# GroupNorm attention: small vectors loaded as rows and turned by TensorE, weight parts and the first image's parts taken from PSUM banks and raw x, the second image normalised by half chunks

## What was changed

- The small vectors (gn_w, gn_b, the qkv and proj biases) are loaded as 24 rows of 128 values by six DMAs; TensorE turns them, and VectorE copies them out once, before the moments.
- The scale of the normalised x has a stage of tops of its own, worked out between the moments; the tops of the V weights come during the normalisation, and those of q, k and proj weights share a stage.
- ScalarE takes the HI part of image 0's x straight from the raw x with slope and shift; VectorE writes the scaled x to other tiles (`head_y`), and GpSimd takes three of the four LO parts, VectorE the fourth.
- The turned weight blocks go through four banks of SC; ScalarE takes HI and VectorE LO straight from the bank.
- proj_w is loaded in the head and its four blocks are turned there, no longer in the loop of image 1.
- Image 1's moments and its normalisation are done by half chunks of 512 columns, in steps 1 to 37 of image 0.

```diff
-STAT_STEPS = [2, 4, 6, 8]
-MEAN_STEP = 11
-VAR_STEP = 15
-RSQRT_STEP = 16
-NORM_STEPS = [18, 20, 22, 24]
-PARTS_STEPS = [20, 22, 24, 28]
+STAT_STEPS = [1, 3, 4, 6, 7, 8, 10, 11]
+MEAN_STEP = 15
+VAR_STEP = 19
+RSQRT_STEPS = [20, 21, 22]
+SLOPE_STEP = 23
+NORM_STEPS = [25, 27, 29, 30, 32, 34, 35, 37]
...
-HEAD_FILLERS = (w_items("v", range(8, 12)) + v_items(0, 0, 4) + w_items("qk", (4, 0)) + v_items(0, 4, 5)
-                + w_items("qk", (5, 1)) + v_items(0, 5, 6) + w_items("qk", (6, 2)) + v_items(0, 6, 7)
-                + w_items("qk", (7, 3)) + v_items(0, 7, 8) + qk_items(0, 0) + qk_items(0, 1)[:1])
+V_BLOCKS = w_items("v", range(8, 12))
+QK_BLOCKS = w_items("qk", (4, 0, 5, 1, 6, 2, 7, 3))
+P_BLOCKS = w_items("p", range(12, 16))
+V0, QK00 = v_items(0, 0, 8), qk_items(0, 0)
+HEAD_FILLERS = (V_BLOCKS + V0[0:4] + QK_BLOCKS[0:2] + V0[4:5] + QK_BLOCKS[2:4] + V0[5:6] + QK_BLOCKS[4:6]
+                + V0[6:7] + QK_BLOCKS[6:8] + V0[7:8] + QK00[0:1] + P_BLOCKS[0:1] + QK00[1:2] + P_BLOCKS[1:2]
+                + QK00[2:3] + P_BLOCKS[2:3] + QK00[3:4] + P_BLOCKS[3:4] + qk_items(0, 1)[:1])
...
-    spread(qk_items(1, 1) + qk_items(1, 2), 0, [3, 2, 3, 2, 3, 2, 3, 3])
-    + spread(w_items("p", range(12, 16)), 21, [1])
-    + spread(qk_items(1, 3), 25, [2, 3, 2, 2])
+    spread(qk_items(1, 1) + qk_items(1, 2) + qk_items(1, 3), 0, [3, 3, 3, 3, 3, 3, 3, 2, 3, 3, 3, 2])
...
+def head_bank(F):
+    if FILLERS[F][0] == "w":
+        return "SC", W_BEFORE[F] % 4
+    return "FB" if QKV_BEFORE[F] % 2 == 0 else "TO", 0
...
-        yf = sb("yf", [P, HALF], F32)
+        yf = sb("yf", [P, 2, HALF], F32)
...
-        wpn = xc[:].rearrange("p k t -> p (k t)")[:, 0:4 * C].rearrange("p (m c) -> p m c", c=C)
+        wpn = PTD[:].rearrange("p a b c t -> p (a b c t)").bitcast(F32)[:, 0:4 * C] \
+            .rearrange("p (m c) -> p m c", c=C)
+        bq, bp = vecs[:, 0:12], vecs[:, 12:16]
+        gwb = vecs[:, 16:24].rearrange("p (k c) -> p k c", k=2)
...
+        lent = at_flat[:, 4 * T:8 * T].bitcast(F32).rearrange("p (k t) -> p k t", t=T)
+        head_y = [Pr[:, 0, :], Pr[:, 1, :], lent[:, 0, :], lent[:, 1, :]]
...
+            sp.dma_start(wpn, proj_w.rearrange("(m p) c -> p m c", p=P)).then_inc(wp_loaded, 16)
...
-                if n == WP_LOAD_STEP:
-                    for kc in range(KC):
-                        sp.wait_ge(xn_done[kc], 2)
-                    sp.dma_start(wpn, proj_w.rearrange("(m p) c -> p m c", p=P)).then_inc(wp_loaded, 16)
...
+                    if n % 3 == 0 and item in (("v", 0, 0, 0), ("v", 1, 0, 0), ("v", 1, 4, 0), ("qk", 1, 0, 0)):
+                        pe.wait_ge(xn_done[kc], 1 if b == 0 else 2 if item == ("v", 1, 0, 0) else 3)
...
+            pe.wait_ge(vecs_loaded, 6 * 16)
+            nc.tensor.transpose(VECS_TURNED, vec_rows[:], id32[0:24, 0:24]).then_inc(vecs_turned, 1)
+            tops_to_row(IN_TOPS)
+            tops_to_all(IN_TOPS)
...
-                wait(pe, y_done, F - 1)
+                wait(pe, y_done, user_of_bank_ahead(F) + 1)
                 if item == ("v", 0, 0, 0):
-                    pe.wait_ge(filler_out, 4)
+                    pe.wait_ge(y_done, 4)
                 if item[0] == "qk" and item[3] == 0:
-                    pe.wait_ge(filler_out, QKV_BEFORE[NUMBER["w", "qk", item[2], 0]] + 1)
-                filler(item, bank=HEAD_BANKS[F % 2])
-                if F == V_TOPS_AFTER:
+                    pe.wait_ge(y_done, NUMBER["w", "qk", item[2], 0] + 1)
+                filler(item, bank=head_bank_of(F))
+                if F == 3:
                     tops_to_row(V_TOPS)
                     tops_to_all(V_TOPS)
-                if F == QK_TOPS_AFTER:
-                    tops_to_row(QK_TOPS)
-                if F == QK_TOPS_AFTER + 1:
-                    tops_to_all(QK_TOPS)
+                if F == W_TOPS_AFTER:
+                    tops_to_row(W_TOPS)
+                if F == W_TOPS_AFTER + 1:
+                    tops_to_all(W_TOPS)
+            pe.wait_ge(y_done, NUMBER["w", "p", 15, 0] + 1)
...
-            for part, vec in enumerate((gn_w, gn_b)):
-                act.dma_start(gwb[:, part, :], vec.rearrange("(m p) -> p m", p=P), allow_slow_non_contiguous=True) \
-                    .then_inc(gn_loaded, 16)
-            b_rows = qkv_b.rearrange("(q a k r) -> a k r q", a=2, k=3, r=D)
-            for kind in (2, 1, 0):
-                for a in range(2):
-                    act.dma_start(bq[a * D:(a + 1) * D, kind * 4:kind * 4 + 4], b_rows[a, kind],
-                                  allow_slow_non_contiguous=True).then_inc(bias_loaded, 16)
-            act.dma_start(bp[:], proj_b.rearrange("(m p) -> p m", p=P), allow_slow_non_contiguous=True) \
-                .then_inc(bias_loaded, 16)
+            rows = vec_rows[:].rearrange("p (a r) -> p a r", a=2)
+            act.dma_start(vec_rows[16:20, :], gn_w.rearrange("(m p) -> m p", p=P)).then_inc(vecs_loaded, 16)
+            act.dma_start(vec_rows[20:24, :], gn_b.rearrange("(m p) -> m p", p=P)).then_inc(vecs_loaded, 16)
+            b_rows = qkv_b.rearrange("(q a k r) -> k q a r", a=2, k=3, r=D)
+            for kind in range(3):
+                act.dma_start(rows[kind * 4:kind * 4 + 4], b_rows[kind]).then_inc(vecs_loaded, 16)
+            act.dma_start(vec_rows[12:16, :], proj_b.rearrange("(m p) -> m p", p=P)).then_inc(vecs_loaded, 16)
             def w_sums(kind):
                 act.wait_ge(w_loaded[kind], 32)
                 for m in range(kind * 4, kind * 4 + 4):
-                    ins = nc.scalar.activation(unused[:, m, :], wn[:, wn_at(m), :], ACT.Abs,
+                    ins = nc.scalar.activation(unused[m], wn[:, wn_at(m), :], ACT.Abs,
                                                accum_out=row_sum[:, m:m + 1])
                 ins.then_inc(w_summed, 1)
...
+            def normalised_hi_from_x(kc):
+                act.wait_ge(norm_ready, 1)
+                nc.scalar.activation(XN[:, 0, HI, kc, :], xc[:, kc, :], ACT.Identity, bias=shift[:, kc:kc + 1],
+                                     scale=slope[:, kc:kc + 1]).then_inc(xh_done, 1)
+            def normalised_hi(k):
+                kc, half = k % KC, k // KC
+                cols = slice(half * HALF, (half + 1) * HALF)
+                act.wait_ge(xy_done, KC + k + 1)
+                nc.scalar.activation(XN[:, 1, HI, kc, cols], xc[:, kc, cols], ACT.Copy).then_inc(xh_done, 1)
+            def w_parts_hi(item, bank):
+                _, kind, m, _ = item
+                act.wait_ge(filler_psum, NUMBER[item] + 1)
+                if kind == "v":
+                    act.wait_ge(w_scales_ready, 1)
+                else:
+                    act.wait_ge(w_scales_ready, 2)
+                W, c = w_of(m)
+                k = scale_of(m)
+                nc.scalar.activation(W[:, HI, :, c * P:(c + 1) * P], bank.rearrange("p (k c) -> p k c", c=P),
+                                     ACT.Identity, scale=w_scale[:, k:k + 1]).then_inc(w_hi, 1)
...
+            def vecs_taken():
+                dve.wait_ge(vecs_turned, 1)
+                v.tensor_copy(vecs[:], VECS_TURNED).then_inc(vecs_ready, 1)
+                dve.wait_ge(vecs_ready, 1)
+            def in_tops_ready():
+                chain.later(v.scalar_tensor_tensor(gws[:], gwb, -1.0, gwb, ALU.mult, ALU.max))
+                dve.wait_ge(dve_chain, chain.n)
+                chain(v.scalar_tensor_tensor(gws[:, 0, :], gws[:, 0, :], SPAN, gws[:, 1, :], ALU.mult, ALU.add))
+                v.tensor_reduce(top_in[:, 0:1], gws[:, 0, :], AX.X, ALU.max).then_inc(tops, 1)
...
+            def w_parts_lo(item, bank):
+                _, kind, m, _ = item
+                dve.wait_ge(w_hi, W_BEFORE[NUMBER[item]] + 1)
+                W, c = w_of(m)
+                cols = slice(c * P, (c + 1) * P)
+                k = scale_of(m)
+                v.scalar_tensor_tensor(W[:, LO, :, cols], bank.rearrange("p (k c) -> p k c", c=P),
+                                       w_scale[:, k:k + 1], W[:, HI, :, cols], ALU.mult, ALU.subtract) \
+                    .then_inc(y_done, 1)
+            def half_moments(X, kc, half):
                 dve.wait_ge(xc_loaded[kc], X * 16 + 16)
-                for k in range(2):
-                    chain.later(v.bn_stats(halves[:, kc, 6 * k:6 * k + 6], xc[:, kc, k * HALF:(k + 1) * HALF]))
+                chain.later(v.bn_stats(halves[:, kc, 6 * half:6 * half + 6],
+                                       xc[:, kc, half * HALF:(half + 1) * HALF]))
+            def channel_moments(kc):
...
+            def normalised_from_x(kc):
+                dve.wait_ge(norm_ready, 1)
+                v.tensor_scalar(head_y[kc], xc[:, kc, :], slope[:, kc:kc + 1], shift[:, kc:kc + 1],
+                                ALU.mult, ALU.add).then_inc(xy_done, 1)
...
-                wait(dve, filler_out, QKV_BEFORE[F] - (F < len(HEAD_FILLERS)))
+                wait(dve, filler_out, QKV_BEFORE[F] - 1)
                 y = scaled_result(F)
-                if kind == "w":
```

(226 more changed lines are left out.)

84 lines of the change are left out of this document (28 added, 56 removed).

## The computation

```python
# x (16, 512, 32, 32) f32; qkv_w (1536, 512), proj_w (512, 512); 32 groups, 8 heads of 64 channels
xf = x.reshape(b, c, t)                                   # t = 1024
xg = xf.reshape(b, 32, -1)
xn = (xg - mean(xg)) * rsqrt(var(xg) + 1e-5)              # per group
xn = xn.reshape(b, c, t) * gn_w[:, None] + gn_b[:, None]
qkv = einsum('oc,bct->bot', qkv_w, xn) + qkv_b[:, None]
q, k, v = split(qkv.reshape(b * 8, 192, t), 3, axis=1)
weight = softmax(einsum('bct,bcs->bts', q * s, k * s), axis=-1)   # s = 64 ** -0.25
a = einsum('bts,bcs->bct', weight, v).reshape(b, c, t)
out = xf + einsum('oc,bct->bot', proj_w, a) + proj_b[:, None]
```

## Baseline

| | before |
|---|---|
| median of 3 runs | 503.5 us (502.85 to 503.83) |
| the profiled execution | 503.96 us |
| its span, slowest core | 502.0 us (cores 496.0 to 502.0) |
| PE busy | 433.8 us, 86% |
| DVE busy | 350.9 us, 70% |
| ACT busy | 364.6 us, 73% |
| POOL busy | 342.7 us, 68% |

### One profiled run, no edit

How to read it: one execution, slowest core, us unless ns; L and a number is a source line. 1 busy time by engine, 2 the same in 40 slices (tenths; PEclk the granted TensorE clock), 3 DMA queues, 4 the chain that set the end, 5 groups by cost and what they waited for, 6 DMA issues and landing times.

```text
span 502.0 us, 12776 instructions; the slowest of 8 cores (496.0 to 502.0 us)
## 1 busy us (share of the span) xinstructions
PE 433.8 (86%) x5009; PEld 253.1 (50%) x5009; DVE 350.9 (70%) x687; ACT 364.6 (73%) x539; POOL 342.7 (68%) x304
## 2 busy tenths in 40 slices
PE   0205989887898899999999999999799999999976
PEld 0202444344464455656655566656455565565552
DVE  2456643698778977778786788877677877777622
ACT  1226242688788899898998889889798889878810
POOL 1014475675679998878887787777877767666831
PEclk9999999999899999999999999999899999999999
DMA  7914300196677678998987879789677899999983
GB/s 184 214 21 125 128 0 1 27 149 120 117 127 127 114 123 151 193 169 129 152 134 115 139 141 125 130 147 125 126 114 142 130 170 198 169 211 193 217 188 127
DMA packets 211898, 67.94 MB, mean 135 GB/s; under 512 B 204672, under 2 KB 204672, under 8 KB 211840
## 3 DMA queue, kind: packets, MB, share of 16 engines
q1 hardware_dynamic: 208624, 67.13, 73.8%
q10 hardware_dynamic: 3216, 0.01, 0.5%
HBM read 12.60 MB, written 4.19 MB: 33 GB/s over the span
## 4 chain that ended last, share of the span: by engine, by line
PE 57%; POOL 11%; DVE 10%; DMA 9%; ACT 4%; issue 3%; ACTq 2%; SPq 1%; DVEq 0%; POOLq 0%
PE FB L478 20%; PE SC L510 13%; PE AV L560 13%; PE TO L537 6%; POOL PHL L1104 5%; DMA bp<-in_L_conv_proj_b_dram 4%; DMA out_dram<-xres 3%; PE TO L478 3%; DMA xres<-in_x_dram 2%; DVE nmax L953 2%; ACT Pr L691 2%; ACTq L669 2%; PE TO L570 2%; POOL XN L1079 1%; POOL QK L1099 1%
## 5 line engine op out<-in xcount | busy, mean ns | idle before, releaser
L1104 POOL TENSOR_TENSOR PHL<-Pr,PHL 128x768 f16<-128x768 f32 x128 | 210.0, 1644 | 65.4 <-ACT PHL L702 64.9
L691 ACT ACTIVATE Pr<-SC,nbias,sscale 128x1024 f32<-128x1024 f32 (+1 forms) x154 | 160.4, 1059 | 45.4 <-DVE nbias L954 38.4
L953 DVE TENSOR_REDUCE nmax<-SC 128x1 f32<-128x1024 f32 x102 | 124.5, 1220 | 43.1 <-PE SC L510 41.7
L702 ACT ACTIVATE PHL<-Pr 128x768 f16<-128x768 f32 x128 | 108.1, 844 | 4.1
L510 PE MATMUL SC<-QK 64*128 64x512 f16 x768 | 106.7, 383 | 1.4 <-ACT Pr L691 1.2
L560 PEld LDWEIGHTS AV<-V,PTD 128*128 128x128 f16 x2304 | 87.5, 98 | 31.0 <-DVE on L974 1.6
L560 PE MATMUL AV<-V,PTD 128*128 128x65 f16 (+1 forms) x2304 | 91.3, 194 | 2.6 <-DVE on L974 1.5
L478 PE MATMUL FB<-XN,Wqkv 128*128 128x512 f16 x360 | 90.7, 380 | 1.2 <-DVE yf L942 0.7
L966 DVE TENSOR_TENSOR PTE<-TO,PTE 128x256 f16<-128x256 f32 x128 | 53.6, 418 | 26.2 <-ACT PTE L708 25.1
L537 PE MATMUL TO<-id,Pr 128*128 128x128 f32 x256 | 54.0, 293 | 8.3 <-DVE PTE L966 4.3
L537 PEld LDWEIGHTS TO<-id,Pr 128*128 128x128 f32 x256 | 27.2, 141 | 50.5 <-issue 35.0
(11 more groups left out here) (132 smaller groups left out, 448.7 us busy)
## 6 DMA issues: line engine op xcount, KB each, us to landing
xc<-in_x_dram SPq DMA_DIRECT2D x8, 512.0 KB, 5.9
xres<-in_x_dram SPq DMA_DIRECT2D x16, 256.0 KB, 3.8
out_dram<-xres SPq DMA_DIRECT2D x16, 256.0 KB, 3.6
QK<-in_L_conv_qkv_w_dram SPq DMA_DIRECT2D x6, 512.0 KB, 15.0
PTD<-PHL SPq DMA_TRANSPOSE x128, 3.9
xc<-in_L_conv_proj_w_dram SPq DMA_DIRECT2D x1, 1024.0 KB, 7.8
bq<-in_L_conv_qkv_b_dram ACTq DMA_DIRECT2D x6, 1.0 KB, 15.0
gwb<-in_L_conv_gn_w_dram ACTq DMA_DIRECT2D x1, 2.0 KB, 5.3
```

The lines of the kernel that those rows point to most:

```text
L691: ins = nc.scalar.activation(Pr[:, n % 2, cols], banks, ACT.Exp, bias=nbias[:, n % 4:n % 4 + 1], scale=sscale[:, 0:1])
L702: nc.scalar.activation(PHL[:, n % NPHL, HI], Pr[:, n % 2, 0:DC], ACT.Copy).then_inc(ph_done, 1)
L953: chain(v.tensor_reduce(nmax[:, q:q + 1], scores_of(n)[0][1], AX.X, ALU.max, negate=True))
L1104: v.tensor_tensor(PHL[:, n % NPHL, LO], Pr[:, n % 2, 0:DC], PHL[:, n % NPHL, HI], ALU.subtract).then_inc(pl_done, 1)
```

## On the chip

Faster: a run takes 3.5% less time than it did.

The kernel after takes 486.46 us (median of 4 runs, 484.73 to 486.79), against 503.66 us of before beside it: the ratio is 0.965, 95% interval 0.9621 to 0.968, so 17.2 us faster. The profiled execution has a span of 484.6 us on its slowest core (479.8 to 484.6), against 502.0 us.

What follows compares the result with a forecast made beforehand. In the head the chain of waits, not an engine, was taken as the bound; TensorE bounds image 1's loop. Terms 13 + 3.5 + 1.5 = 18 us gave 485 us, range 479 to 492.

Steps and rivals of the forecast that it cites:

- an earlier V start: In the head: first V matmul at about 32 us instead of 45.2 us, 13 us earlier.
- cheaper weight parts: Between V and the first scores: weight parts through four other banks and without GpSimd give back about 3.5 us.
- the proj blocks: Four blocks of 0.66 us, 2.6 us, enter the head and leave the loop of image 1: zero in sum.
- the loop of image 0: GpSimd is busy 37.15 of 40 us during image 1's normalisation; spreading it in half chunks gives perhaps 1.5 us.
- the wait for the small vectors: In the head: VectorE stands until 29.0 us for the last bias load; loading rows of 512 bytes removes this wait.
- The slopes: In the head: slopes for image 0's normalisation ready near 21.4 us, with the input scale worked out between the moments.
- From V to the first scores: Takes 45.5 us before: 41.2 us tiles and weight blocks, 4.3 us waits and last parts; 3.5 us back, 2.6 us added.
- The strongest case against: In the head: vectors land at 29 us, V starts no earlier, image 1's normalisation stalls V tiles: 506 us; slower had 0.03.

## Review

### Why the prediction came out as it did

**The direction and the sum held, but the terms did not: they cancelled.** Forecast were 485 us (479 to 492), measured 486.5. The sum was 13 us for an earlier V start, 3.5 us for cheaper weight parts, nothing for the proj blocks (2.6 us into the head and out of the loop of image 1), 1.5 us for the loop of image 0, together 18; measured were 17.2. By stages of the profiled cores the forecast was 13, 0.9, 1.5 and 2.6 us for V start, rest of the head, loop of image 0 and loop of image 1; measured were 10.0, 2.7, a loss of 3.4, and 8.7. That both add up to 18 us is luck.

**The main cause: the wait for the small vectors.** It was read rightly: before, VectorE stood 7.6 us until the last bias load landed at 29.0 us, and that wait came last in the head. With the loads by rows alone, put into the kernel before, the kernel took 492.1 us, a ratio of 0.9758 (0.9728 to 0.9787), so this part gives 12 of the 17 us. In that kernel the first V matmul starts at 34.9 us in the median of the cores, against 43.9 us before. What the prediction did not see is that the big loads land earlier with them: with 60 packets instead of 3216 the last chunk of x was there 2.5 us earlier in the median of the cores (11.5 against 14.0 us).

**The V start, 13 us forecast, 10.0 us measured on the profiled core.** The step that failed was to put the vectors ahead of the first moments at no cost. They land at 12.3 us, and VectorE waits for them ahead of the first moments, so that the inverse standard deviation was finished at 24.9 us, against 20.8 us before. The slopes, forecast for 21.4 us, were ready at 25.5 us; from there to V were 9.6 us, a little less than the forecast 10.6. The new order gained about as much as this wait lost, so that V starts where it does with the rows alone (34.6 and 34.9 us in the median of the cores). With the first two chunks' moments taken ahead of the vectors V started at 31.9 us, close to the 32 us of the forecast, and the kernel took 484.3 us.

**From V to the first scores, 45.5 us before, 42.8 us after.** Forecast were 3.5 us less for the weight parts and 2.6 us more for four proj blocks, 0.9 us less in sum; it was 2.7 us less. In the timeline the waits for the shared result buffer are gone, and a block of four turns takes 0.44 us of TensorE's time between two tiles, not the 0.66 us that was forecast.

**The loop of image 0, 1.5 us of gain forecast, 3.4 us of loss measured.** This is the step that failed in its sign: spreading image 1's normalisation in half chunks. Smaller pieces were counted as a gain, and the order in which the engines hand them on was left out. Before, ScalarE rounds a chunk of x at the earliest two steps after VectorE has scaled it. After, both stand in the same step: VectorE scales the half chunk last in its step, ScalarE waits for it and only then starts the next exponential. ScalarE stood 10.6 us for eight half chunks, and the 16 steps that hold them (24 to 40 of 64) took 57.2 us instead of 46.9; the 24 steps ahead of them gave back 6.9 us. With the rounding and the low part moved one step later and nothing else changed, that idle time was 0, the steps took 47.9 us, and the kernel took 477.7 us, 8.7 us less than the change as it was made. Moved so, the later and finer normalisation is a gain: the lead over the kernel before grows from 13.3 us at the loop's first step to 19.2 us at step 40.

**The loop of image 1, 2.6 us forecast for the proj blocks there, 8.7 us measured.** The prediction priced them at TensorE's own time. Before, four blocks in four steps shared one bank and one result buffer: TensorE stood 3.7 of 26.2 us there, its granted clock was 0.93 on average and 0.50 for 2 us behind a wait of 1.8 us, and turns and scores there took 1.1 and 1.3 us instead of 0.6 and 0.8. With the load, sums, tops and blocks of the proj weight left out of the kernel before it took 497.7 us, 6.1 us less (4.4 to 7.9). Another 2 us are left over; they fit the q/k tiles being spread over the steps of the blocks, where otherwise TensorE stands 1.7 us, but no run had this spreading alone.

**The strongest case against** was that the vectors would land as late as the biases had, near 29 us, ahead of the moments. The mechanism is there, since VectorE does wait, but only until 12.3 us. With the first two chunks' moments ahead of the wait V started 2.9 us earlier in the median of the cores. That is the least that it costs: VectorE still stood 3.9 us there. The stall of image 1's normalisation that this case also named did come, at ScalarE and not at the V tiles.

The Trainium skill, page "DMA: Bandwidth & Descriptors", section "Rules for kernel authors", says that a strided last dimension becomes one descriptor per element and should be made contiguous. The packets agree: 3216 before, 60 after, for the same 3072 values (0.01 MB).

### What to carry to other kernels

A small transposed load can hold a whole head and slow the big loads beside it; load it by rows, turn it on chip, and put the wait for it behind work that does not need it. When a piece of work is handed from one engine to another inside a pipelined loop, try a step between the two: here the receiving engine otherwise stood in every such step for work that the other does last. Price a piece of work that is moved by what the others wait around it, not by the time of its own engine.

### What the runs showed of the hardware

Some VectorE instructions took longer beside GpSimd's, and not all. In the kernel after, GpSimd subtracts SBUF tiles of 128x1024 three times in a row, from 26.86 us (2.32 us long), from 29.1 us (2.75 us) and from 31.86 us (2.57 us). VectorE's scaling of a 2x2 tile took 1.78 us and ended at 29.20 us, as the first subtraction did (29.18 us). A scaling of 128x1024 took 0.80 us when it started ahead of a subtraction or together with one (26.39 and 29.12 us), and 2.04 us when it started amid the second (30.40 us), and it ended about 0.5 us after it:

```profile
26.39 0.80 DVE L976 TENSOR_SCALAR Pr<-xc,slope,shift 128x1024 f32<-128x1024 f32 x1
...
27.42 1.78 DVE L846 TENSOR_SCALAR topd<-id,top 2x2 f32<-2x2 f32 x1
29.12 0.80 DVE L976 TENSOR_SCALAR AT<-xc,slope,shift 128x1024 f32<-128x1024 f32 x1
...
30.40 2.04 DVE L976 TENSOR_SCALAR AT<-xc,slope,shift 128x1024 f32<-128x1024 f32 x1
```

```profile
L1153 POOL TENSOR_TENSOR XN<-Pr,XN x2: 2319/2536/2752, 26.9 to 29.1; 128x1024 f16<-128x1024 f32 x2
L1153 POOL TENSOR_TENSOR XN<-AT,XN x1: 2567/2567/2567, 31.9 to 31.9; 128x1024 f16<-128x1024 f32 x1
```

Reductions, reciprocals and scalings of one column in the same stretch kept their 0.14 to 0.27 us. In the loop the same scaling of 512 columns took 537 to 1814 ns. The Trainium skill, page "VectorE: DVE Perf Modes", section "Two Vector instructions with no wait between them", names a second SBUF read interface of VectorE that it shares with GpSimd, for two tensor inputs or a two-port mode. These spans fit that, but no run here took GpSimd's work away to show it.
